# A selective scan with a mixture of experts beside it: GpSimd makes the second half's dt and dt x u at steps 7 and 14 of a block in place of steps 0 and 4

### What does this kernel compute?

```python
xn = _layernorm(x)
# mixer, on rmsnorm(xn)
xp, z = jnp.split(x @ in_proj_w.T, 2, axis=-1)
u = silu(causal_conv4(xp) + conv_b)
x_dbl = u @ x_proj_w.T
dt = softplus(x_dbl[..., :16] @ dt_proj_w.T + dt_proj_b)
B, C = x_dbl[..., 16:32], x_dbl[..., 32:]
def step(h, ts):
    dA = jnp.exp(dt_t[..., None] * A)
    h = h * dA + (dt_t * u_t)[..., None] * B_t[:, None, :]
    return h, jnp.einsum('bds,bs->bd', h, C_t)
y = (ys + u * D) * silu(z)
s = xn + y @ out_proj_w.T
s = s + silu(rmsnorm(s) @ mlp_w1.T) @ mlp_w2.T
# mixture of experts on xn: top 2 of 8, hidden size 1024
g = silu(sum_k gate_k * (relu(xn @ w1[e_k] + b1[e_k]) @ w2[e_k] + b2[e_k]))
out = x + s * g
```

### What does the change do?

Two numbers in the list of steps. The second half's dt addition (DTA1) goes from 64 to 71, its dt x u product (DTU1) from 68 to 78: with GpSimd's step of delay, from steps 1 and 5 of the block's own list to steps 8 and 15. The first half's two operations, every other engine's order and all buffers stay as they are. Block 0, which has its own list, is not touched, so seven blocks are.

```diff
 STEPS_A = {"LOADX": 0, "XR": 7, "TR0": 11, "TR1": 13, "XD": 40, "BOUT": 42, "DT0": 44, "DT1": 46, "DT2": 48, "DT3": 50,
-           "SPE": 51, "SPL": 52, "DTA0": 53, "DTU0": 55, "DTA1": 64, "DTU1": 68}
+           "SPE": 51, "SPL": 52, "DTA0": 53, "DTU0": 55, "DTA1": 71, "DTU1": 78}
```

### What did one profiled run look like?

The page is one execution under the profiler, slowest core; times in us unless marked ns, Lnnn a source line. Parts: engine busy times, 40 slices in busy tenths (PEclk is TensorE's granted clock), DMA queues, the critical chain, the costliest instruction groups (busy, mean ns, idle before and its releaser), DMA issues.

```text
span 1473.6 us, 17729 instructions
## 1 busy us (share of the span) xinstructions
PE 1266.0 (86%) x4990; PEld 919.5 (62%) x4990; DVE 1251.9 (85%) x1559; ACT 894.3 (61%) x1972; POOL 1174.7 (80%) x626
## 2 busy tenths in 40 slices
PE   3876677989988988989998997999989998989987
PEld 2552222777766857866776766775867676746556
DVE  6589989899979997989889997999889988977853
ACT  4543435676857666676767675776757574645531
POOL 0444868788999889987999889988999799987840
PEclk8567887999999998999999999999999999979989
DMA  5764455787597758975798768886888579466641
GB/s 176 248 225 139 147 180 174 259 247 221 172 341 246 221 153 254 295 257 181 211 308 246 231 183 283 257 274 186 262 275 269 173 208 307 146 201 214 207 129 54
DMA packets 151554, 322.68 MB, mean 219 GB/s; under 512 B 21384, under 2 KB 36112, under 8 KB 146080
## 3 DMA queue, kind: packets, MB, share of 16 engines
q1 hardware_dynamic: 132256, 269.77, 54.8%
q0 software_dynamic: 13056, 41.95, 12.3%
q10 hardware_dynamic: 6144, 9.83, 1.9%
HBM read 256.61 MB, written 39.71 MB: 201 GB/s over the span
## 4 chain that ended last, share of the span: by engine, by line
POOL 33%; issue 28%; PE 15%; DVE 6%; ACT 3%; DMA 0%; POOLq 0%; DVEq 0%; ACTq 0%
POOL hxc L793 16%; POOL dbu L782 11%; PE prod L1074 10%; DVE state L1481 4%; POOL hxc L801 2%; PE prod L1126 2%; PE prod L1269 1%; PE prod L1270 1%; POOL dt L814 1%; POOL dtu L821 1%; POOL slot_x L767 1%; ACT late L1040 1%; DVE hxc L1437 1%; ACT state L869 1%; POOL hxc L808 1%
## 5 line engine op out<-in xcount | busy, mean ns | idle before, releaser
L1481 DVE TENSOR_TENSOR_SCAN state<-state,carry,dbu 128x512 f32<-128x512 f32 x512 | 657.7, 1284 | 92.5 <-ACT state L869 57.3
L782 POOL TENSOR_TENSOR dbu<-dtu,bb 128x1024 f32<-128x1024 f32 x244 | 599.7, 2464 | 50.9 <-DVE state L1481 50.5
L793 POOL TENSOR_TENSOR hxc<-hxc 128x1024 f32<-128x1024 f32 x155 | 374.9, 2419 | 96.9 <-DVE hxc L1437 96.8
L869 ACT ACTIVATE state<-dt,par 128x512 f32<-128x512 f32 x512 | 352.7, 692 | 55.7 <-DVE hxc L1437 40.6
L1437 DVE TENSOR_TENSOR hxc<-state,cb 128x512 f32<-128x512 f32 x512 | 353.8, 691 | 36.8 <-DVE state L1481 1.0
L1074 PE MATMUL prod<-late 128*128 128x256 f32 x1136 | 273.7, 399 | 50.3 <-DMA late<-moe 29.2
L1074 PEld LDWEIGHTS prod<-late 128*128 128x128 f32 x1136 | 230.6, 206 | 89.6 <-issue 60.2
L1074 PE MATMUL prod<-xsT,late 128*128 128x256 f32 (+1 forms) x1280 | 264.8, 362 | 14.5 <-DVE xc L1504 6.6
L1074 PEld LDWEIGHTS prod<-xsT,late 128*128 128x128 f32 x1280 | 224.8, 194 | 56.1 <-issue 20.3
L1126 PE MATMUL prod<-hxc,ident 128*128 128x512 f32 x212 | 120.8, 703 | 34.0 <-DVE hxc L1437 27.8
L867 ACT COPY carry<-state 128x1 f32<-128x1 f32 x384 | 60.8, 158 | 141.9 <-DVE hxc L1437 134.0
(11 more groups left out here) (171 smaller groups left out, 1321.9 us busy)
## 6 DMA issues: line engine op xcount, KB each, us to landing
cb<-bc_rows SPq DMA_DIRECT2D x256, 256.0 KB, 4.5
bb<-bc_rows SPq DMA_DIRECT2D x244, 256.0 KB, 5.3
late<-moe SPq DMA_DIRECT2D x80, 512.0 KB, 5.6
late<-moe SPq DMA_DIRECT2D x40, 1024.0 KB, 6.6
hxc<-hxc POOLq DMA_DIRECT2D x36, 512.0 KB, 7.5
slot_x<-xc SPq DMA_DIRECT2D x18, 512.0 KB, 5.3
xs<-slot_x SPq DMA_DIRECT2D x31, 256.0 KB, 5.8
slot_y<-ys ACTq DMA_DIRECT2D x31, 256.0 KB, 5.4
```

The source lines that it names most:

```text
L782: nc.gpsimd.tensor_tensor(dbu[:, v % 3, :, :], dtu[:, n % 2, 2 * h:2 * h + 2, :], b, ALU.mult).then_inc(dbu_ready, 1)
L793: nc.gpsimd.tensor_tensor(hxc[:, to, :, :], hxc[:, to, :, :], hxc[:, piece, :, :], ALU.add).then_inc(summed, 1)
L869: nc.scalar.activation(state[:, k % STATES, :], dt[:, (2 * n + h) % 3, k % 2, :], ACT.Exp, scale=par[:, P_ALOG + col(k):P_ALOG + col(k) + ...
L1481: nc.vector.tensor_tensor_scan(state[:, k % STATES, :], state[:, k % STATES, :], dbu[:, v % 3, c, :], carry[:, n % 2, col(k):col(k) + 1], ...
```

### How long did it take before?

| what | value |
|---|---|
| time, median of 3 runs | 1466.16 us |
| profiled execution, its own time | 1475.34 us |
| its span | 1473.6 us |
| TensorE (PE) busy | 1266.0 us, 86% |
| VectorE (DVE) busy | 1251.9 us, 85% |
| GpSimd (POOL) busy | 1174.7 us, 80% |
| ScalarE (ACT) busy | 894.3 us, 61% |
| GpSimd dt x u x B, L782, x244 | 599.7 us, 2464 ns each |
| GpSimd dt addition, L814, x16 | 39.5 us, 2469 ns each |
| GpSimd dt x u, L821, x16 | 38.7 us, 2419 ns each |

### What was predicted before the run?

The prediction bounded the gain by 20.4 us of VectorE's waits for GpSimd's product, counted on a third, about 7 us, and so took 1466.2 - 7 = 1459 us, with a range of 1450 to 1468 us.

### What happened to the run time?

About level: a run takes 0.43% less time than it did.

The change takes 1461.46 us (median of 20 runs) where the kernel before takes 1469.12 us (median of its 20 runs beside them). The ratio is 0.9957, 95% interval 0.9942 to 0.9973: a gain of 0.43%, about 6.3 us of 1469 (4.0 to 8.5 us). The two medians lie 7.7 us apart, which is inside that interval; what follows goes by the ratio.

The account below looks back on a forecast made before the run.

Parts of the forecast that it names:

- The outcome given the highest chance: Whole kernel: faster by over 0.5%, chance 0.48.
- the next one: Whole kernel: a time within 0.5% of the kernel before, chance 0.42; slower had 0.10.
- The waits of 0.94, 0.58 and 1.55 us would go: At one block boundary, VectorE's three waits for GpSimd's dt x u x B product, 3.07 us together, should go.
- Seven boundaries would give such a saving, bounded by 20.4 us of waits for GpSimd's product: Seven boundaries: 7 x 3.07 would be 21 us; VectorE's waits of 34.1 us less 13.7 at the start bound it at 20.4.
- TensorE and ScalarE would take back a part, so that a third of 20.4 us is left: VectorE also waits for these engines, 57.3 us for ScalarE; about 7 us of gain was counted on.
- GpSimd's lead at step 15 would absorb the dt x u product: VectorE arrives about 3 us earlier at step 15; GpSimd's lead there, with its full backlog, is enough to absorb that.
- the products for steps 2 to 7 come earlier: In GpSimd's queue, products for steps 2 to 7 come up to 5.2 us earlier, those up to step 14 some 2.6 us.
- The way to a slower kernel, 1475 us: At step 14 dt x u meets VectorE's convolutions and GpSimd's sums: 2.5 us at each of seven boundaries, half hidden; slower 0.10.

### Why was the prediction right, and where it was wrong?

(Blocks are numbered from 0 and each has 64 scan steps; the change touches the boundaries into blocks 1 to 7.) The main cause of the gain: at two of the seven block boundaries GpSimd had a backlog, and VectorE's scans waited for products that stood behind the second half's dt addition and dt x u product. Started 14 and 22 us later in the block, those two operations no longer hold up the scans of steps 6, 8 and 10. In two traces each of the kernel before and of the changed one, steps 0 to 16 of blocks 4 and 6 take 40.4 and 41.6 us before and 37.5 and 37.5 us after: 7.1 us gained. The change as a whole gained 6.3 us by the ratio 0.9957 (4.0 to 8.5 us), where 7 us was forecast. The forecast of 1459 us counted from 1466.16 us; beside the changed kernel's 1461.46 us the kernel before took 1469.12. The outcome given the highest chance, faster by over 0.5%, is not what was measured: 0.43% lies in the next one, and the interval (0.27 to 0.58%) reaches into both.

- **The waits of 0.94, 0.58 and 1.55 us would go.** Right. They are gone in both traces of the changed kernel. With the dt x u product moved alone, the kernel took 1465.25 us (ratio 0.998), and only the last of them went. The two operations were put at up to 5.2 us by their reported durations; by the spacing of the starts the products for steps 6 and 8 came 2.3 us earlier in the block and that for step 10 4.6 us.
- **Seven boundaries would give such a saving, bounded by 20.4 us of waits for GpSimd's product.** This step failed. In the kernel before only the boundaries into blocks 4 and 6 have waits of weight behind the moved operations: 3.07 and 3.60 us; block 7 has 0.55 us in one of two traces, blocks 1, 2, 3 and 5 none. The sum that the change could remove was 7.2 us, about a third of the bound. The rest of the 20.4 us lies at steps 2 and 4, ahead of the moved operations, and at step 60, just behind the first half's two operations, which the change leaves in place. At blocks 1, 2, 3 and 5 VectorE waits for ScalarE's decays at steps 2 to 6, 1.7 to 8.0 us at each, and not for GpSimd at steps 6 to 10. That the first wait spares it the second is a reading of the trace, and no run tested it.
- **TensorE and ScalarE would take back a part, so that a third of 20.4 us is left.** The third was a guess for two things at once, the waits that fall before the moved operations and what the other engines take back, and that it came near is partly luck. The first alone makes the third: 7.2 of 20.4 us. The second was small in sum, 1.2 us: over steps 0 to 32, blocks 4 and 6 together took 164.5 and 163.8 us before and 157.8 and 158.7 us after, 5.9 us less in the mean, nearly all of the 6.3 us. It fell on one block: in block 4 steps 16 to 32 took 41.80 and 40.94 us before, 43.15 and 44.01 us after, 2.2 us back in the mean.
- **What takes it back in block 4.** VectorE waits for ScalarE's decays in that stretch, 2.5 and 1.7 us before, 3.9 and 4.7 us after, and TensorE has 175 matmuls in it instead of 162, as the earlier stretch now holds fewer (151 and 156 instead of 171 and 164). ScalarE's wait for the matmul ahead of its convolution copy rose from 1.1 us to 2.7 and 3.0 us. The reading is that VectorE came earlier and TensorE's backlog came due behind step 16. A kernel with the old order whose two operations did only 16 of 512 columns took 43.35 us in this stretch as well, so it is not GpSimd's new order that does it.
- **Block 6 kept its gain.** Its steps 16 to 32 even fell by 1.0 us (40.67 to 39.68); a wait of 1.0 us for a tanh and one of 0.5 us for a decay went, one of 0.7 us for GpSimd came. In its steps 0 to 16 not all of the 4.1 us is GpSimd's: the three waits are 3.60 us, a wait of 1.1 us for a matmul went too, and TensorE's granted clock there was 0.92 in both traces before and 1.00 in both after. Which of these brought the other is not shown. Block 7 stays unsettled over steps 0 to 32: 77.2 and 77.3 us before, 77.8 and 75.9 us after.
- **GpSimd's lead at step 15 would absorb the dt x u product.** Right but for small change: the new waits are 0.18 to 0.54 us at step 12 (blocks 4 and 6) and 0.7 us at step 20 of block 6. With the two operations cut to 16 of 512 columns the kernel took 1462.21 us, a ratio of 0.9947 (0.9924 to 0.997) against 0.9957. The wait at step 12 shows the distance between GpSimd's steps and VectorE's: a product that GpSimd forms at its step 8 feeds VectorE's step 12, four steps later. The prediction said that the products for steps 2 to 7 come earlier; by this distance it is those for steps 6 to 19.
- **The way to a slower kernel, 1475 us.** It did not come. The dt x u product beside VectorE's convolutions costs nothing that shows: VectorE's convolution operation takes 740 ns in the mean before and after, its scan 1284 ns and its product by C 691 ns both times. In the kernel before, the 343 scans with a GpSimd operation beside at least 95% of them took 1284 ns, the 75 with none beside them 1285 ns. With both operations moved later still, to steps 19 and 23, the kernel took 1465.4 us (ratio 0.9971, interval 0.9947 to 0.9994), still faster than before. The Trainium skill, "SBUF — State Buffer", section "Who interferes with whom", says that a VectorE instruction with at most one SBUF input, outside the two-port modes, does not contend with GpSimd. The scan and the product each read one input tile from the state buffer in PSUM and one from SBUF, and the trace agrees with that rule.

### What carries over to other kernels?

Look for an engine that works through a stretch without a pause while another waits for it again and again by half a microsecond, and ask of each operation in its queue when its result is first read. One that is read more than 20 steps later can give its place to those that are read in four, if the lead of the queue at its new place covers it: GpSimd had no pause through steps 0 to 32 of block 6, and the price there was waits of up to 0.54 and 0.7 us. Count the waits that stand behind that operation at every repetition, not at one: here two of seven boundaries had 6.7 of the 7.2 us.

### What did the runs show of the hardware?

Two executions of the same kernel can differ by more than this change gains. The changed kernel had spans of 1454.3 and 1468.3 us, at mean granted clocks of TensorE of 0.932 and 0.916. In steps 32 to 48 of blocks 2, 3 and 6, where TensorE is busy for over 90% of the time, a stretch takes 40.6, 41.6 and 40.6 us with the clock at 1.00 and 42.2, 43.2 and 42.3 us with it at 0.96, which is 1.6 to 1.7 us each. In blocks 2 and 3 either kernel showed either length; block 6 had the shorter one in one trace of the changed kernel alone. In these two traces the three stretches make up 4.8 of the 14 us; the rest was not taken apart. The two levels are 2.4 and 1.2 GHz, so a mean of 0.96 is a short while at the lower one. A pair of traces therefore can't be compared by its spans; stretches that repeat to a few hundredths of a microsecond can.

GpSimd's reported durations don't add up. The mean of its 244 dt x u x B products rose from 2464 to 2503 ns between the two first profiles, but a sum of the changed kernel reported with 2.54 us is followed by the next operation's start after 2.31 us (753.73 to 756.04), and GpSimd's busy time as a whole is the same (1174.7 and 1174.3 us). The Trainium skill, "Perfetto Trace Analysis", section "GPSIMD Engine Instruction", says to time GpSimd by the spacing of the starts of consecutive instructions and not by the reported duration; the trace agrees.
